# Operands of the FP4 quantisation in PSUM, its two halves interleaved across sequences, and one step of it on ScalarE, in the last stage of a six-stage decoder kernel

## The chip, the cores and the metric

The kernel runs on one core of a Trainium2 chip. The metric is device time of the whole launch in microseconds (us). Three runs of the kernel before gave 3589.93, 3590.36 and 3594.74 us; the median is 3590.36 us. A verdict on the changed kernel is a comparison with this one.

## The reference, cut to what matters

The program is a decoder of two layers on 64 sequences of 128 tokens with 128 features, in float32. The change touches the last stage, `_L1_ffn_ref`, and in it the quantisation:

```python
def fp4_quant_dequant(x):                      # blocks of 16 along the last dim
    xb = x.reshape(shape[:-1] + (shape[-1] // BLOCK, BLOCK))
    scale = jnp.max(jnp.abs(xb), axis=-1, keepdims=True) / 6.0
    scale = jnp.maximum(scale, jnp.float32(1e-12))
    xn = xb / scale
    idx = jnp.searchsorted(_MID, jnp.abs(xn))
    q = _GRID[idx] * jnp.sign(xn) * scale
...
gate = fp4_linear(x, w_gate)                   # 128 -> 352, input and weight quantised
y = fp4_linear(x, w_up)                        # 128 -> 352
h = jax.nn.silu(gate) * y
return fp4_linear(h, w_down)                   # 352 -> 128, h quantised again
...
x = x + _L1_ffn_ref(_layernorm(x, axis=-1), ...)
```

## The kernel before

The six stages run one after the other with barriers between them. All of `X` (64 sequences, tokens on the partitions) stays in SBUF. The last stage, `stage_fp4_ffn`, first quantises and transposes the three weights (`fp4_weights`), then passes over the 64 sequences. The order on each engine is written out by hand: every engine has a function `step(b, p, last)`, `over_sequences` calls it for b = 0 to 65, and semaphores join the engines. `inside(b)` is true for 0 to 63.

For one sequence the work is this. DVE takes the statistics of the layer norm (`norm_statistics`, `norm_moments`), POOL makes the reciprocal root (`norm_rsqrt`), DVE writes the normalised tile `ln.xn` (`norm_apply`). The quantisation is seven DVE operations in a chain (`fp4_step`, k = 0 to 6): block maximum, scale, reciprocal, `v` = x/scale, `power` (the exponent bits of v), `magic` (a constant that rounds v to its grid when added and subtracted), `sum` = v + magic. POOL does the last two (`fp4_round`): sum - magic, and that times the scale, which is `q`. There are two sets of buffers, `fx` for the input (128 columns) and `fh` for h (352 columns).

PE's `up` transposes `fx.q` into `pm`; ACT copies that to `xT`; PE multiplies it into `pg` (gate) and `pu` (up). ACT's `gate` makes `gated` = silu(pg), and DVE's `product` makes h = pu * gated. PE's `down` transposes `fh.q` into `ph` (three pieces), ACT's `copy_hT` copies them to `hT` in two instructions, PE multiplies them into `py`, and DVE's `residual` adds `py` to X.

In one step PE does `up(b + 2)`, then `down(b - 1)`; ACT does `copy_xT(b + 2)`, `gate(b + 2)`, `copy_hT(b - 1)`. Each engine takes its instructions in this order. DVE does the input's quantisation of b + 3 and that of h of b, instruction by instruction in turn, with the other small operations between them.

Of the kernel before, what the change touches and what calls it, by code (L numbers as in the profile page):

```python
# [2172 lines left out]
class Fp4Buffers:  # L2173


    def __init__(self, mem, name, n):
        nb = n // QB
        self.amax = mem.sbuf(f"{name}_amax", [128, nb])
        self.scale = mem.sbuf(f"{name}_scale", [128, 2, nb])
        self.rscale = mem.sbuf(f"{name}_rscale", [128, nb])  # L2180
        self.v = mem.sbuf(f"{name}_v", [128, n])
        self.power = mem.sbuf(f"{name}_power", [128, n])
# [17 lines left out]
def fp4_step(dve, f, x, b, p, k):  # L2200


    if k == 0:
        if due(b - 1):
            dve.wait_ge(f.q_done, b - 1)
        op = dve.tensor_reduce(f.amax[:], blocks(x), AX.X, ALU.max, apply_absolute_value=True)  # L2206
    else:
        dve.wait_ge(f.steps, FP4_STEPS * b + k)
    if k == 1:
        op = dve.tensor_scalar(f.scale[:, p], f.amax[:], 1.0 / 6.0, 1e-12, ALU.mult, ALU.max)  # L2210
    if k == 2:
        op = dve.reciprocal(f.rscale[:], f.scale[:, p])  # L2212
    if k == 3:
        op = dve.tensor_tensor(blocks(f.v[:]), blocks(x), per_block(f.rscale[:]), ALU.mult)  # L2214
    if k == 4:
        op = dve.tensor_scalar(f.power[:].bitcast(U32), f.v[:].bitcast(U32), EXPONENT_BITS, None, ALU.bitwise_and)  # L2216
    if k == 5:
        op = dve.tensor_scalar(f.magic[:, p], f.power[:], 1.0, FP4_MAGIC, ALU.max, ALU.mult)  # L2218
    if k == 6:
# [4 lines left out]

def fp4_round(eng, f, b, p, q_read):
# [22 lines left out]
def stage_fp4_ffn(nc, X, w, consts, tiles):  # L2248

    with ExitStack() as ctx:  # L2250
# [26 lines left out]
        with nc.Block() as block:  # L2277
# [10 lines left out]
            def _(pe):  # L2288
                def up(b, p):
# [305 lines left out]
```

## Time and profile before

| | |
|---|---|
| median of 3 runs | 3590.36 us |
| profiled execution, its time | 3575.12 us |
| profiled execution, its span | 3573.3 us |
| last stage, from its first DVE operation | 3192.7 us of the span to the end |
| first and last transpose of the regular steps | 3233.7 and 3547.0 us |

The busy shares of the page are means over six stages that differ; PE is busy 89% of the whole span, DVE 72%, ACT 63%, POOL 43%. For the change only the last stage counts. A line of the timeline gives start, duration, engine, source line, operation, output and inputs, and in brackets how long the engine sat idle before it and what ended that. The granted TensorE clock is a share of 2.4 GHz: 0.50 is the lower level (1.2 GHz), 1.00 the upper one.

### The profile page before, as it was taken

What the parts mean: (1) busy time and instruction counts of PE and PEld (TensorE: products, weight loads), DVE (VectorE), ACT (ScalarE), POOL (GpSimd) and SP (SyncE); (2) the same over time, 40 slices, a digit from 0 to 9 for tenths busy, and PEclk for the clock granted to TensorE, in tenths of its full rate; (3) what the DMA queues carried; (4) which work ended last, traced back from release to release, by engine and by line L of the source; (5) the groups of instructions that cost most, each with busy time, mean ns of one, the idle gap of its engine ahead of it and who ended that gap; (6) DMA issues with size and microseconds to landing.
All of it is one profiled execution on the core that took longest, in us unless ns stands there. A gap on an engine that the chain in (4) does not pass through costs nothing. (4 is left out here: it accounts for less than half of the span.)

```text
span 3573.3 us, 97672 instructions
## 1 busy us (share of the span) xinstructions
PE 3189.5 (89%) x27357; PEld 2323.9 (65%) x27357; DVE 2583.1 (72%) x8325; ACT 2243.1 (63%) x8816; POOL 1543.9 (43%) x2512
## 2 busy tenths in 40 slices
PE   8999999899999999999999995888997999977676
PEld 4665666677777777777777774665674666654444
DVE  7888888577777777777777774115666888879997
ACT  6888888565666566656665663335776999972221
POOL 6888888111111111111111110005655777756665
PEclk9999999899999999999999998999998999987966
DMA  4000000100000000000000000320000000000000
GB/s 140 0 0 0 0 0 0 74 5 7 7 7 7 6 7 7 7 7 6 7 7 6 7 5 26 85 79 25 17 15 5 6 5 5 5 3 6 12 12 18
DMA packets 80620, 57.47 MB, mean 16 GB/s; under 512 B 24801, under 2 KB 74413, under 8 KB 80160
## 3 DMA queue, kind: packets, MB, share of 16 engines
q1 hardware_dynamic: 76192, 45.27, 4.4%
q0 software_dynamic: 4096, 8.16, 0.7%
q8 instruction: 160, 2.62, 0.3%
q14 instruction: 172, 1.41, 0.1%
HBM read 32.67 MB, written 20.97 MB: 15 GB/s over the span
## 5 line engine op out<-in xcount | busy, mean ns | idle before, releaser
L895 DVE COPY b_prT<-b_tr 128x512 f32<-128x512 f32 x512 | 351.0, 686 | 310.5 <-PE b_tr L785 259.2
L1120 ACT ACTIVATE b_pr<-b_sc,b_low 128x205 f32<-128x205 f32 x1024 | 430.8, 430 | 64.2 <-DVE b_low L871 32.6
L1178 POOL TENSOR_TENSOR b_ln_var<-b_ln_mean_var,all_eps 128x1 f32<-128x1 f32 x64 | 12.1, 189 | 997.8 <-DVE b_ln_mean_var L140 997.8
L785 PE MATMUL b_tr<-all_ident,b_pn 128*128 128x128 f32 x2048 | 321.9, 280 | 80.2 <-DVE b_prT L895 54.4
L478 ACT ACTIVATE a_pr<-a_sc,a_low 128x128 f32<-128x128 f32 x1024 | 364.2, 381 | 37.1 <-POOL a_pn L522 26.2
L886 DVE TENSOR_SCALAR b_pn<-b_pr,b_rec 128x205 f32<-128x205 f32 x1024 | 300.0, 335 | 55.4
L785 PEld LDWEIGHTS b_tr<-all_ident,b_pn 128*128 128x128 f32 x2048 | 224.7, 141 | 173.8 <-issue 133.7
L2085 ACT ACTIVATE f_pr<-f_sc,f_low 128x77 f32<-128x77 f32 x1024 | 319.0, 335 | 11.1 <-DVE f_low L1976 3.0
L513 POOL TENSOR_TENSOR a_kx<-a_qk,w_hsel 128x512 f32<-128x512 f32 x256 | 291.8, 1151 | 2.4 <-DVE a_qk L349 2.4
L265 PE MATMUL a_sc<-a_kx,a_qk 128*128 128x512 f32 x512 | 262.9, 595 | 0.0
L871 DVE TENSOR_REDUCE b_low<-b_sc 128x4 f32<-128x820 f32 x256 | 256.1, 1001 | 9.3 <-PE b_sc L773 9.3
L773 PE MATMUL b_sc<-b_kT,b_q 64*128 64x205 f32 x2048 | 247.3, 359 | 0.0
L478 ACT ACTIVATION_READ_ACCUMULATOR a_pr<-a_sc,a_low 128x1 f32 x1024 | 226.3, 221 | 0.0
L2085 ACT ACTIVATION_READ_ACCUMULATOR f_pr<-f_sc,f_low 128x1 f32 x1024 | 221.6, 216 | 0.0
L802 PE MATMUL b_pm<-b_prT,b_vt 128*64 128x128 f32 x2048 | 212.8, 285 | 7.0 <-issue 5.1
L276 PEld LDWEIGHTS a_tr<-all_ident,a_pn 128*128 128x128 f32 x1024 | 127.7, 141 | 135.0 <-issue 126.6
L1120 ACT ACTIVATION_READ_ACCUMULATOR b_pr<-b_sc,b_low 128x1 f32 x1024 | 208.8, 204 | 0.0
L802 PE MATMUL b_pm<-b_prT,b_vm 128*64 128x128 f32 x2048 | 200.8, 273 | 0.0
L487 ACT ACTIVATE a_prT<-a_tr 128x512 f32<-128x512 f32 x256 | 155.1, 606 | 68.0 <-PE a_tr L276 68.0
L367 DVE TENSOR_REDUCE a_low<-a_sc 128x4 f32<-128x512 f32 x256 | 173.4, 677 | 30.8 <-PE a_sc L265 30.3
L773 PEld LDWEIGHTS b_sc<-b_kT,b_q 64*128 64x128 f32 x2048 | 166.2, 186 | 43.7 <-issue 40.6
L1129 ACT ACTIVATE b_oT<-b_pm 128x256 f32<-128x256 f32 x256 | 97.7, 381 | 130.5 <-PE b_pm L802 129.1
(289 smaller groups left out, 8810.8 us busy)
## 6 DMA issues: line engine op xcount, KB each, us to landing
scratch_x<-b_zeros SPq DMA_DIRECT2D x12, 512.0 KB, 5.0
e_xr<-scratch_x SPq DMA_DIRECT2D x24, 256.0 KB, 2.9
scratch_y<-e_yr SPq DMA_DIRECT2D x24, 256.0 KB, 2.4
all_X<-in_x SPq DMA_DIRECT2D x8, 512.0 KB, 6.9
e_w<-in_e_w SPq DMA_DIRECT2D x16, 256.0 KB, 2.9
out_x<-all_X SPq DMA_DIRECT2D x8, 512.0 KB, 3.2
w_mask<-in_mask SPq DMA_DIRECT2D x1, 2464.0 KB, 9.0
b_cT<-in_ctxT SPq DMA_DIRECT2D x32, 77.0 KB, 1.9
```

What stands on the lines that cost most here:

```text
L265: pe.matmul(sc[:, u % 2], qk[:, p, 0], kx[:, p, u], start=False, stop=True).then_inc(scored, 1)
L367: dve.tensor_reduce(low[:, u % 2], sc[:, u % 2].rearrange("p (g k) -> p g k", g=NG), AX.X, ALU.min).then_inc(low_found, 1)
L478: op = act.activation(pr[:, u % 2, g], sc[:, u % 2, 128 * g:128 * g + 128], ACT.Exp, bias=low[:, u % 2, g:g + 1], scale=-1.0, accum_out=su ...
L513: pool.tensor_tensor(kx[:, p, u], qk[:, p, 1].unsqueeze(1).broadcast_to([128, NG, 128]), hsel[:, NG * u:NG * u + NG].unsqueeze(2).broadcas ...
L773: last = pe.matmul(sc[:, j % 2, h, KN * i:KN * i + KN], q[r, p, 2 * j + i], kT[r, p, 2 * j + i], start=True, stop=True, tile_position=(XD ...
L785: last = pe.transpose(tr[:, o:o + 128], pn[:, j % 2, 2 * i + h, 128 * t:128 * t + 128], consts.ident[:])
L802: last = pe.matmul(po[XD * h:XD * h + XD, 128 * i:128 * i + 128], v[:, p, f:f + XD], prT[:, j % 2, i, h, t], start=t == 0, stop=t == 1, ti ...
L871: dve.tensor_reduce(low[:, j % 2].rearrange("p (i h) -> p h i", h=2), sc[:, j % 2, :, 0:2 * KN].rearrange("p h (i k) -> p h i k", i=2), AX ...
L886: op = dve.tensor_scalar(pn[:, j % 2, g, 0:KN], pr[:, j % 2, g, 0:KN], rec[:, j % 2, g:g + 1], None, ALU.mult)
L895: dve.tensor_copy(prT[:, j % 2, i].rearrange("p h t q -> p (h t q)"), tr[:]).then_inc(prT_made, 1)
L1120: op = act.activation(pr[:, j % 2, g, 0:KN], sc[:, j % 2, h, KN * i:KN * i + KN], ACT.Exp, bias=low[:, j % 2, g:g + 1], scale=-1.0, accum_ ...
L2085: op = act.activation(pr[:, u % 2, g], sc[:, u % 2, CK * g:CK * g + CK], ACT.Exp, bias=low[:, u % 2, g:g + 1], scale=-1.0, accum_out=sums[ ...
```

## The change

`Fp4Buffers` gets its operands from outside. The stage's `pg` shrinks from two PSUM banks to one, and two banks, `pfx` and `pfh`, are taken for DVE alone. The block maximum and its reciprocal (`t`) and `v` lie there, for `fx` also `power`; `scale`, `magic`, `sum` and the input `x` stay in SBUF. For `fh` (and for the weights) step k = 5 moves to ACT as two instructions, `fp4_magic`: max(power, 1) * M becomes relu(power * M - M), then + M. The old step k = 6 is now `fp4_sum`; for `fh` DVE does it one step later. `norm_apply` leaves DVE: POOL also makes `minus_mean` and `shift`, and ACT writes `ln.xn` (`normalise`). PE and ACT now do `up`, `copy_xT` and `gate` for b + 1 in place of b + 2, the product stands in the same step as its quantisation, and the prologue quantises two inputs in place of three.

```diff
@@ -2166,25 +2166,27 @@
...
 
 class Fp4Buffers:
 
 
-    def __init__(self, mem, name, n):
-        nb = n // QB
-        self.amax = mem.sbuf(f"{name}_amax", [128, nb])
+
+    def __init__(self, mem, name, v, t, power=None):
+        n, nb = v.shape[1], t.shape[1]
+        self.v, self.t = v, t
+        self.on_act = power is None
...
-        self.v = mem.sbuf(f"{name}_v", [128, n])
...
         self.q = mem.sbuf(f"{name}_q", [128, 2, n])
@@ -2201,32 +2203,60 @@
...
     if k == 0:
+        if due(b):
+            dve.wait_ge(f.steps, f.n * b)
+        op = dve.tensor_reduce(f.t, blocks(x), AX.X, ALU.max, apply_absolute_value=True)
+    else:
+        dve.wait_ge(f.steps, f.n * b + k)
+    if k == 1:
         if due(b - 1):
             dve.wait_ge(f.q_done, b - 1)
-        op = dve.tensor_reduce(f.amax[:], blocks(x), AX.X, ALU.max, apply_absolute_value=True)
+        op = dve.tensor_scalar(f.scale[:, p], f.t, 1.0 / 6.0, 1e-12, ALU.mult, ALU.max)
+    if k == 2:
+        op = dve.reciprocal(f.t, f.scale[:, p])
+    if k == 3:
+        if due(b):
+            dve.wait_ge(f.sum_done, b)
+        op = dve.tensor_tensor(blocks(f.v), blocks(x), per_block(f.t), ALU.mult)
+    if k == 4:
+        if f.on_act and due(b):
+            dve.wait_ge(f.magic_done, 2 * b)
+        op = dve.tensor_scalar(f.power.bitcast(U32), f.v.bitcast(U32), EXPONENT_BITS, None, ALU.bitwise_and)
...
+        op = dve.tensor_scalar(f.magic[:, p], f.power, 1.0, FP4_MAGIC, ALU.max, ALU.mult)
+    op.then_inc(f.steps, 1)
+
+
+def fp4_magic(act, f, consts, b, p):
+
+    act.wait_ge(f.steps, f.n * b + f.n)
+    if due(b - 1):
+        act.wait_ge(f.round_done, b - 1)
+    act.activation(f.magic[:, p], f.power, ACT.Relu, bias=consts.magic[:, 0:1], scale=FP4_MAGIC)\
+        .then_inc(f.magic_done, 1)
+    act.wait_ge(f.magic_done, 2 * b + 1)
+    act.activation(f.magic[:, p], f.magic[:, p], ACT.Identity, bias=consts.magic[:, 1:2]).then_inc(f.magic_done, 1)
+
+
+def fp4_sum(dve, f, b, p):
+
+    if due(b - 1):
+        dve.wait_ge(f.round_done, b - 1)
+    if f.on_act:
+        dve.wait_ge(f.magic_done, 2 * b + 2)
     else:
-        dve.wait_ge(f.steps, FP4_STEPS * b + k)
...
-        op = dve.scalar_tensor_tensor(out=f.sum[:, p], in0=f.v[:], scalar=FP4_SHRINK, in1=f.magic[:, p],
-                                      op0=ALU.mult, op1=ALU.add)
-    op.then_inc(f.steps, 1)
+        dve.wait_ge(f.steps, f.n * b + f.n)
+    dve.scalar_tensor_tensor(out=f.sum[:, p], in0=f.v, scalar=FP4_SHRINK, in1=f.magic[:, p], op0=ALU.mult,
+                             op1=ALU.add).then_inc(f.sum_done, 1)
@@ -2259,7 +2289,7 @@
         h = mem.sbuf("h", [128, GI])
         hT = mem.sbuf("hT", [128, 3, 128])
         pm = mem.psum("pm", [128, 512])
-        pg = mem.psum("pg", [128, 2, 512])
+        pg = mem.psum("pg", [128, 512])
         pu = mem.psum("pu", [128, 2, 512])
         ph = mem.psum("ph", [128, 512])
         py = mem.psum("py", [128, 512])
...
         y_made, y_added, stored = mem.sem("y_made"), mem.sem("y_added"), mem.sem("stored")
-        fx, fh = Fp4Buffers(mem, "fx", D), Fp4Buffers(mem, "fh", GI)
+        pfx = mem.psum("pfx", [128, 512])
+        pfh = mem.psum("pfh", [128, 512])
+        fh = Fp4Buffers(mem, "fh", pfh[:, 0:GI], pfh[:, GI:GI + GI // QB])
+        fx = Fp4Buffers(mem, "fx", pfx[:, 0:D], pfx[:, 2 * D:2 * D + D // QB], pfx[:, D:2 * D])
@@ -2294,7 +2330,9 @@
                     if due(b - 1):
                         pe.wait_ge(h_done, b - 1)
                     pe.wait_ge(xT_copied, b + 1)
-                    pe.matmul(pg[:, p, 0:GI], xT[:], wT[:, 0], start=True, stop=True)
+                    if due(b):
+                        pe.wait_ge(gated_done, b)
+                    pe.matmul(pg[:, 0:GI], xT[:], wT[:, 0], start=True, stop=True)
                     pe.matmul(pu[:, p, 0:GI], xT[:], wT[:, 1], start=True, stop=True).then_inc(gu_made, 1)
 
...
 
                 def step(b, p, last):
-                    if inside(b + 2):
-                        up(b + 2, p)
+                    if inside(b + 1):
+                        up(b + 1, 1 - p)
                     if inside(b - 1):
                         down(b - 1, 1 - p)
 
...
             @block.scalar
             def _(act):
+                def normalise(b, p):
+                    if due(b - 1):
+                        act.wait_ge(fx.steps, fx.n * (b - 1) - 2)
+                    act.wait_ge(shift_done, b + 1)
+                    act.activation(ln.xn[:, p], X[:, b], ACT.Identity, bias=shift[:, p:p + 1],
+                                   scale=ln.rstd[:, p:p + 1]).then_inc(ln.xn_done, 1)
+
                 def copy_xT(b):
                     if due(b):
                         act.wait_ge(gu_made, b)
@@ -2333,7 +2377,7 @@
                     if due(b - 1):
                         act.wait_ge(h_done, b - 1)
                     act.wait_ge(gu_made, b + 1)
-                    act.activation(gated[:, p], pg[:, p, 0:GI], ACT.Silu).then_inc(gated_done, 1)
+                    act.activation(gated[:, p], pg[:, 0:GI], ACT.Silu).then_inc(gated_done, 1)
 
                 def copy_hT(b):
                     if due(b):
@@ -2344,22 +2388,28 @@
                     act.activation(hT[0:GI - 256, 2], ph[0:GI - 256, 256:384], ACT.Copy).then_inc(hT_copied, 1)
 
                 def step(b, p, last):
-                    if inside(b + 2):
-                        copy_xT(b + 2)
-                        gate(b + 2, p)
+                    if inside(b + 1):
+                        copy_xT(b + 1)
+                    if inside(b + 3):
+                        normalise(b + 3, 1 - p)
+                    if inside(b + 1):
+                        gate(b + 1, 1 - p)
+                    if inside(b):
+                        fp4_magic(act, fh, consts, b, p)
                     if inside(b - 1):
                         copy_hT(b - 1)
 
-                for b in (0, 1):
-                    copy_xT(b)
-                    gate(b, b)
+                for b in range(3):
+                    normalise(b, b % 2)
+                copy_xT(0)
+                gate(0, 0)
                 over_sequences(act, step, **steps)
...
+                    if due(b):
@@ -2367,52 +2417,78 @@
                     dve.wait_ge(y_made, b + 1)
                     dve.tensor_tensor(X[:, b], py[:, 0:128], X[:, b], ALU.add).then_inc(y_added, 1)
 
+                def x_step(b, p, k):
+                    if inside(b):
+                        fp4_step(dve, fx, ln.xn[:, p], b, p, k)
+
+                def h_step(b, p, k):
+                    if inside(b):
+                        fp4_step(dve, fh, h[:], b, p, k)
+
                 def step(b, p, last):
 
+                    if inside(b + 2):
+                        dve.wait_ge(ln.xn_done, b + 3)
+                    x_step(b + 2, p, 0)
+                    if inside(b):
+                        product(b, p)
+                    x_step(b + 2, p, 1)
+                    if inside(b):
+                        dve.wait_ge(h_done, b + 1)
+                    h_step(b, p, 0)
+                    x_step(b + 2, p, 2)
+                    if inside(b - 1):
+                        fp4_sum(dve, fh, b - 1, 1 - p)
+                    for k in range(1, 4):
+                        h_step(b, p, k)
+                        x_step(b + 2, p, k + 2)
+                    h_step(b, p, 4)
+                    if inside(b + 2):
+                        fp4_sum(dve, fx, b + 2, p)
                     if inside(b + 4):
                         norm_statistics(dve, ln, X[:, b + 4], b + 4, p)
-                    for k in range(FP4_STEPS):
-                        if k == 0 and inside(b + 3):
-                            dve.wait_ge(ln.xn_done, b + 4)
-                        if inside(b + 3):
-                            fp4_step(dve, fx, ln.xn[:, 1 - p], b + 3, 1 - p, k)
-                        if k == 0 and inside(b):
-                            dve.wait_ge(h_done, b + 1)
-                        if inside(b):
-                            fp4_step(dve, fh, h[:], b, p, k)
-                        if k == 1 and inside(b + 4):
-                            norm_moments(dve, ln, p)
-                        if k == 2 and inside(b - 2):
-                            residual(b - 2)
-                    if inside(b + 1):
-                        product(b + 1, 1 - p)
+                    if inside(b - 2):
+                        residual(b - 2)
                     if inside(b + 4):
-                        norm_apply(dve, ln, X[:, b + 4], b + 4, p)
+                        norm_moments(dve, ln, p)
...
             @block.gpsimd
             def _(pool):
+                def norm(b, p):
+                    if due(b - 1):
+                        pool.wait_ge(ln.xn_done, b - 1)
+                    pool.wait_ge(ln.moments_done, b + 1)
+                    pool.tensor_tensor(ln.var_eps[:, p:p + 1], ln.mv[:, p, 1:2], consts.eps[:, 0:1], ALU.add)\
+                        .then_inc(ln.eps_added, 1)
+                    pool.tensor_tensor(minus_mean[:, p:p + 1], ln.mv[:, p, 0:1], consts.minus_one[:, 0:1], ALU.mult)
+                    pool.wait_ge(ln.eps_added, b + 1)
+                    pool.tensor_tensor(ln.rstd[:, p:p + 1], ln.var_eps[:, p:p + 1], consts.minus_half[:, 0:1], ALU.pow)\
+                        .then_inc(ln.rstd_done, 1)
+                    pool.wait_ge(ln.rstd_done, b + 1)
+                    pool.tensor_tensor(shift[:, p:p + 1], minus_mean[:, p:p + 1], ln.rstd[:, p:p + 1], ALU.mult)\
+                        .then_inc(shift_done, 1)
+
                 def step(b, p, last):
-                    if inside(b + 4):
-                        norm_rsqrt(pool, ln, consts, b + 4, p)
                     if inside(b + 3):
-                        fp4_round(pool, fx, b + 3, 1 - p, xT_made)
-                    if inside(b):
-                        fp4_round(pool, fh, b, p, hT_made)
-
-                for b in range(4):
-                    norm_rsqrt(pool, ln, consts, b, b % 2)
-                    if b < 3:
+                        norm(b + 3, 1 - p)
+                    if inside(b - 1):
+                        fp4_round(pool, fh, b - 1, 1 - p, hT_made)
+                    if inside(b + 2):
+                        fp4_round(pool, fx, b + 2, p, xT_made)
+
+                for b in range(3):
+                    norm(b, b % 2)
+                    if b < 2:
                         fp4_round(pool, fx, b, b % 2, xT_made)
                 over_sequences(pool, step, **steps)
...
+                for k in range(fp4.n):
                     fp4_step(dve, fp4, raw[:, n], n, n % 2, k)
+                fp4_sum(dve, fp4, n, n % 2)
...
+                fp4_magic(act, fp4, consts, n, n % 2)
                 act.wait_ge(made, n + 1)
```

ACT, one step of the regular loop, before. `all_magic` is the small constant tile with -M and M; `g_` stands for the last stage.

```order
L2329 REGISTER_ALU
L2330 ACTIVATE g_xT<-g_pm 128x128
L2336 ACTIVATE g_gated<-g_pg 128x352
L2342 ACTIVATE g_hT<-g_ph 128x256
L2344 ACTIVATE g_hT<-g_ph 96x128
```

And now, the same step (ISA and REGISTER_ALU rows are waits and the thresholds of waits):

```order
L2374 ACTIVATE g_xT<-g_pm 128x128
L2365 ISA
L2366 REGISTER_ALU
L2367 ISA
L2367 ACTIVATE g_ln_xn<-all_X,g_shift,g_ln_rstd 128x128
L2380 ACTIVATE g_gated<-g_pg 128x352
L2234 ISA
L2237 ACTIVATE g_fh_magic<-g_fh_power,all_magic 128x352
L2239 ISA
L2240 ACTIVATE g_fh_magic<-g_fh_magic,all_magic 128x352
L2386 ACTIVATE g_hT<-g_ph 128x256
L2388 ACTIVATE g_hT<-g_ph 96x128
```

Between `g_gated` and `g_hT` stand two instructions on `g_fh_magic` of the sequence in work, and between `g_xT` and `g_gated` one that writes `g_ln_xn` of a sequence two further on.

DVE, the end of the chains in one step of the loop, before:

```order
L2208 REGISTER_ALU
L2218 TENSOR_SCALAR g_fx_magic<-g_fx_power 128x128
L2208 REGISTER_ALU
L2218 TENSOR_SCALAR g_fh_magic<-g_fh_power 128x352
L2208 REGISTER_ALU
L2220 SCALAR_TENSOR_TENSOR g_fx_sum<-g_fx_v,g_fx_magic 128x128
L2208 REGISTER_ALU
L2220 SCALAR_TENSOR_TENSOR g_fh_sum<-g_fh_v,g_fh_magic 128x352
L2362 REGISTER_ALU
L2364 TENSOR_TENSOR g_h<-g_pu,g_gated 128x352
L156 TENSOR_SCALAR g_ln_xn<-all_X,g_ln_mean_var,g_ln_rstd 128x128
```

And now, the same stretch:

```order
L2216 RECIPROCAL g_pfx<-g_fx_scale 128x8
L2246 REGISTER_ALU
L2248 ISA
L2251 SCALAR_TENSOR_TENSOR g_fh_sum<-g_pfh,g_fh_magic 128x352
L2210 REGISTER_ALU
L2214 TENSOR_SCALAR g_fh_scale<-g_pfh 128x22
L2210 REGISTER_ALU
L2220 TENSOR_TENSOR g_pfx<-g_ln_xn,g_pfx 128x128
L2210 REGISTER_ALU
L2216 RECIPROCAL g_pfh<-g_fh_scale 128x22
L2210 REGISTER_ALU
L2224 TENSOR_SCALAR g_pfx<-g_pfx 128x128
```

The second constant of the 352-column chain is gone from DVE, its sum has moved to near the step's start and belongs to the sequence before, and `g_ln_xn` is no longer written here.

## Rows read from the trace of the kernel before

**Rows 1.** Windows: us, busy of PE, PEld, DVE, ACT, POOL, granted clock, DMA

```profile
3234.00:3550.00 316.00, 224.78 (x834) 142.10 (x833) 301.54 (x1123) 72.90 (x240) 209.57 (x353) 0.79 0.04 12
3326.00:3388.00 62.00, 38.04 (x174) 24.58 (x174) 60.64 (x229) 14.34 (x49) 43.03 (x73) 0.97 0.03 8
```

**Rows 2.** Timeline, PE and ACT in one step at the upper clock level

```profile
3362.82 0.33 PE L2293 MATMUL g_pm<-all_ident,g_fx_q 128*128 128x128 f32 x1 [0.92 <-POOL g_fx_q L2234]
...
3363.61 0.83 PE L2297 MATMUL g_pg<-g_wT,g_xT 128*128 128x352 f32 x2 [0.46 <-ACT g_xT L2330]
...
3365.13 0.46 ACT L2336 ACTIVATE g_gated<-g_pg 128x352 f32<-128x352 f32 x1 [1.66 <-PE g_pu L2298]
...
3365.49 0.38 ACT L2342 ACTIVATE g_hT<-g_ph 128x256 f32<-128x256 f32 x1
...
3366.08 0.94 PE L2311 MATMUL g_py<-g_wdT,g_hT 128*128 128x128 f32 x6 [0.72 <-ACT g_hT L2344]
...
3368.06 0.32 PE L2293 MATMUL g_pm<-all_ident,g_fx_q 128*128 128x128 f32 x1 [1.04 <-POOL g_fx_q L2234]
```

**Rows 3.** Timeline, PE and ACT in one step at the lower clock level

```profile
3400.73 0.42 PE L2293 MATMUL g_pm<-all_ident,g_fx_q 128*128 128x128 f32 x1
...
3401.61 1.51 PE L2297 MATMUL g_pg<-g_wT,g_xT 128*128 128x352 f32 x2 [0.46 <-ACT g_xT L2330]
...
3404.39 0.46 ACT L2336 ACTIVATE g_gated<-g_pg 128x352 f32<-128x352 f32 x1 [2.93 <-PE g_pu L2298]
...
3405.03 0.38 ACT L2342 ACTIVATE g_hT<-g_ph 128x256 f32<-128x256 f32 x1 [0.18 <-PE g_ph L2305]
...
3405.63 1.65 PE L2311 MATMUL g_py<-g_wdT,g_hT 128*128 128x128 f32 x6 [0.69 <-ACT g_hT L2344]
...
3407.07 0.42 PE L2293 MATMUL g_pm<-all_ident,g_fx_q 128*128 128x128 f32 x1
```

**Rows 4.** Timeline, DVE and POOL in one step

```profile
3362.01 0.53 DVE L2364 TENSOR_TENSOR g_h<-g_pu,g_gated 128x352 f32<-128x352 f32 x1
...
3362.45 0.40 DVE L156 TENSOR_SCALAR g_ln_xn<-all_X,g_ln_mean_var,g_ln_rstd 128x128 f32 x1
...
3363.73 0.79 POOL L2234 TENSOR_TENSOR g_fh_q<-g_fh_rounded,g_fh_scale 128x352 f32<-128x352 f32 x1
3363.83 0.72 DVE L2210 TENSOR_SCALAR g_fh_scale<-g_fh_amax 128x22 f32<-128x22 f32 x1
...
3367.10 0.52 DVE L2364 TENSOR_TENSOR g_h<-g_pu,g_gated 128x352 f32<-128x352 f32 x1
```

**Rows 5.** Tiles: instructions, ns min/median/max, first and last start

```profile
L2210 DVE TENSOR_SCALAR g_fh_scale<-g_fh_amax x64: 166/721/727, 3223.9 to 3555.3; 128x22 f32<-128x22 f32 x64
...
L2230 POOL TENSOR_TENSOR g_fx_rounded<-g_fx_sum,g_fx_magic x64: 453/671/677, 3212.0 to 3545.8; 128x128 f32<-128x128 f32 x64
...
L2293 PE MATMUL g_pm<-all_ident,g_fx_q x60: 274/328/421, 3233.7 to 3547.0; 128*128 128x128 f32 x60
```

**Rows 6.** Groups by line and shape: busy us, mean ns, idle before

```profile
L1095 ACT ACTIVATE b_xT<-b_pj,w_gain 128x128 f32<-128x128 f32 x64 | 29.2, 457 | 12.8 <-PE b_pj L734 12.8
...
L2330 ACT ACTIVATE g_xT<-g_pm 128x128 f32<-128x128 f32 x64 | 17.7, 277 | 117.7 <-PE g_pm L2293 117.7
...
L895 DVE COPY b_prT<-b_tr 128x512 f32<-128x512 f32 x512 | 351.0, 686 | 310.5 <-PE b_tr L785 259.2 <-issue 39.2
...
L902 DVE TENSOR_SCALAR b_kT<-b_ck 128x616 f32<-128x616 f32 x64 | 30.2, 471 | 1.5 <-ACT b_ck L1103 1.5
```

**Rows 7.** Timeline, weights and first sequences of the stage

```profile
3194.86 0.36 DVE L2218 TENSOR_SCALAR h_w_magic<-h_w_power 128x384 f32<-128x384 f32 x1
...
3206.61 0.49 ACT L2452 ACTIVATE g_wdT<-h_pt 128x384 f32<-128x384 f32 x1 [3.91 <-PE h_pt L2441]
...
3212.96 0.47 PE L2293 MATMUL g_pm<-all_ident,g_fx_q 128*128 128x128 f32 x1 [6.39 <-POOL g_fx_q L2234]
...
3217.14 0.47 PE L2293 MATMUL g_pm<-all_ident,g_fx_q 128*128 128x128 f32 x1 [0.62 <-POOL g_fx_q L2234]
```

More of the change, by code:

```diff
@@ L2211, in fp4_step @@
[L2211 to L2219, printed above, removed]
-        op = dve.scalar_tensor_tensor(out=f.sum[:, p], in0=f.v[:], scalar=FP4_SHRINK, in1=f.magic[:, p],
-                                      op0=ALU.mult, op1=ALU.add)
@@ L2228, in fp4_round @@
         eng.wait_ge(f.q_done, b)
-    eng.wait_ge(f.steps, FP4_STEPS * b + FP4_STEPS)
+    eng.wait_ge(f.sum_done, b + 1)
     eng.tensor_tensor(f.rounded[:], f.sum[:, p], f.magic[:, p], ALU.subtract).then_inc(f.round_done, 1)
@@ L2360, in product @@
                 def product(b, p):
-                    if due(FP4_STEPS * b):
-                        dve.wait_ge(fh.steps, FP4_STEPS * b)
+                    if due(b):
+                        dve.wait_ge(fh.steps, fh.n * b)
                     dve.wait_ge(gated_done, b + 1)
@@ L2394, in _ @@
                     norm_moments(dve, ln, b % 2)
-                    norm_apply(dve, ln, X[:, b], b, b % 2)
-                    if b < 3:
+                    if b < 2:
                         dve.wait_ge(ln.xn_done, b + 1)
-                        for k in range(FP4_STEPS):
-                            fp4_step(dve, fx, ln.xn[:, b % 2], b, b % 2, k)
-                product(0, 0)
+                        for k in range(fx.n):
+                            x_step(b, b, k)
+                        fp4_sum(dve, fx, b, b)
                 over_sequences(dve, step, **steps)
@@ L2429, in _ @@
             for n in range(3):
-                for k in range(FP4_STEPS):
+                for k in range(fp4.n):
                     fp4_step(dve, fp4, raw[:, n], n, n % 2, k)
+                fp4_sum(dve, fp4, n, n % 2)
                 fp4_round(dve, fp4, n, n % 2, made)
@@ L2464, in __init__ @@
         self.minus_half = mem.sbuf("minus_half", [128, 1])
+        self.minus_one = mem.sbuf("minus_one", [128, 1])
+        self.magic = mem.sbuf("magic", [128, 2])
         self.gate = mem.sbuf("gate", [128, B])
@@ L2505, in _ @@
                 dve.memset(consts.minus_half[:], -0.5).then_inc(const_set, 1)
+                dve.memset(consts.minus_one[:], -1.0)
+                dve.memset(consts.magic[:, 0:1], -FP4_MAGIC)
+                dve.memset(consts.magic[:, 1:2], FP4_MAGIC)
                 dve.memset(placed[-1][1][:], 0.0).then_inc(const_set, 1)
```

21 lines of the change are left out of this document (13 added, 8 removed).

## The prediction

> **What bounds the kernel now.** I read the profile in this order: the windows of the last stage, the timeline of PE and ACT in one step at either clock level, the timeline of DVE and POOL, then single groups for prices. The first regular transpose `g_pm` starts at 3233.7, the 60th at 3547.0 [rows 5]: 59 steps in 313.3 us, 5.31 us each. DVE is busy for 301.54 of 316 us there, PE for 224.78, POOL for 209.57, ACT for 72.90, and the granted clock is 0.79 on average [rows 1]. So DVE looks like the bound, but a second one lies close beneath it.
>
> The first bound is DVE's own step: `g_h` starts at 3362.01 and again at 3367.10, 5.09 us apart; seen from PE in the same stretch it is 5.24 us [rows 2, 4]; 5.17 on average. PE waits then: 0.92 us before `g_pm`, for `g_fx_q` [rows 2].
>
> The second is a ring of PE and ACT. Each takes its instructions in written order, so one step of PE follows the other through ACT: `g_pm`, copy to `g_xT`, `g_pg` and `g_pu`, `g_ph`, copies to `g_hT`, `g_py`, next `g_pm`. At the upper level its pieces are, between starts [rows 2]: `g_pm` to `g_pg` 0.79 (0.74 where `g_pm` didn't have to wait; I take that), `g_pg` to `g_gated` 1.52, `g_gated` to `g_hT` 0.36, `g_hT` to `g_py` 0.59, and from `g_py` on to a `g_pm` that waits for nothing 0.77, my estimate from the 0.94 us of `g_py` less the overlap. Sum 3.98 us, 1.19 us below DVE's. At the lower level the whole ring can be read off: 3400.73 to 3407.07, 6.34 us, with no wait before `g_pm` [rows 3]. There `g_gated` to `g_hT` takes 0.64, since `g_ph` is late. So before the change the lower level is the only thing that makes PE the bound, and DVE's slack swallows part of it.
>
> **The change on DVE.** Four terms, all against 5.17.
> - `g_fh_scale` has 22 columns and takes 0.721 us in the median, 0.166 at least [rows 5]. It starts at 3363.83, just after POOL's `g_fh_q` at 3363.73, and ends with it: 3364.55 against 3364.52 [rows 4]. In the new kernel its source is in PSUM. If that frees it, it goes to about 0.18: -0.54.
> - `g_ln_xn` leaves DVE: 0.40 [rows 4] less the 0.08 by which neighbours overlap: -0.32.
> - the 352-column `magic` leaves DVE: 0.36 for 384 columns [rows 7], 0.33 for 352, less overlap: -0.25.
> - against it, three operations now read PSUM (two of 128 columns, one of 352). From PSUM a copy of 512 columns takes 0.686, from SBUF a one-source operation of 616 columns takes 0.471 [rows 6]. That is about 1 ns a column against 0.5, so +0.07, +0.07, +0.18: +0.32.
> New step of DVE: 5.17 - 0.54 - 0.32 - 0.25 + 0.32 = 4.4 us. No row shows DVE writing PSUM. If nothing of the wait for POOL goes it is 4.9, and if the six results written to PSUM cost 0.05 each beside that, 5.2; if they cost nothing and more latency is hidden by the interleaving, 4.2. I take 4.4.
>
> The first term can be set beside a rule: in the Trainium skill, "SBUF — State Buffer", "Who interferes with whom", DVE in a two-port mode or with two SBUF inputs and GpSimd lock one shared pair of ports for a whole instruction. By that rule POOL gains too, `g_fx_rounded` falling to its least time; without it the DVE step would be 4.9. Neither end reaches the bound that follows.
>
> **The change in the ring.** ACT's step is now `g_xT`, `g_ln_xn`, `g_gated`, `g_fh_magic`, `g_fh_magic`, `g_hT`. The two `g_fh_magic` stand ahead of `g_hT`; behind `g_hT` waits PE's `g_py`, and behind `g_py` on PE the next `g_pm`. So they are in the ring, once each step.
> - One of them: 352 columns cost 0.46 in `g_gated` [rows 2]. They take their bias from a column of SBUF; `b_xT`, with scale and bias so, takes 0.457 against 0.277 of `g_xT` [rows 6], so 0.09 for one. 0.46 + 0.09 = 0.55; with SBUF as source I take 0.57. Bounds: 0.46 (the column is free) and 0.64 (one column costs all 0.18).
> - The second waits for the first's result: 0.57 + 0.05 for the semaphore (my estimate: `g_pm`'s end at 3363.15 to `g_xT` and on to `g_pg` leaves about as much at each hand-over), then `g_hT` follows 0.57 - 0.10 after its start, as it follows `g_gated` 0.36 after it with 0.46. From `g_gated` to `g_hT`: 0.36 + 0.62 + 0.47 = 1.45.
> - Ring at the upper level: 3.98 - 0.36 + 1.45 = 5.07 us (bounds 4.85 and 5.2). At the lower: 6.34 - 0.64 + 1.45 = 7.15 us (6.9 and 7.3).
> What is queued behind: does anything feed the ring late? The first `g_fh_magic` needs `power` of h. DVE starts `g_h` when `g_gated` is done, and `power` is done about 3.4 us later (its step of 4.4 less what stands outside: the input's sum, two norm operations, the residual and the input's first maximum, some 0.2 each); the next `g_gated` ends a ring later, 5.07. So it is ready, with 1.6 us to spare. `g_ln_xn` on ACT runs while PE does `g_pg` and `g_pu`: hidden (ACT idles 1.66 us there). POOL's two extra one-column operations (some 0.2 us each) take it to about 4 us a step, under 5.07. So DVE, freed, waits: some 0.7 us a step, before `g_h`. PE's waits for `g_fx_q` vanish, and its wait for `g_hT` grows from 0.72 to about 1.8 us.
>
> **The clock.** Since the ring is now the bound at both levels, each stretch at the lower one counts in full. 0.79 granted means a share of 0.42 of the time at the lower level and 0.58 at the upper. Steps per us: 0.58/5.07 + 0.42/7.15 = 0.173, so 5.78 us a step. Against 5.31: +0.47 x 59 = +27.7 us. Bounds: at the upper level throughout (before, 62 us ran at 0.97 [rows 1]) 5.07, -14 us; at the lower level throughout 7.15, +109 us.
>
> **The ends.** Each of three weights: `magic` off DVE, -0.40 with its wait; on ACT two of 0.49 + 0.09 [rows 7] and three semaphores, +1.3; `power` from PSUM +0.2: +1.1, x3 = +3.3. Prologue: transposes there are 4.2 us apart [rows 7], one sequence fewer, -4.2; the two others longer by about 0.9 each (ACT and POOL in place of `g_ln_xn`, two operations reading PSUM): -2.4. Tail: the last sum waits for ACT, +0.8. Together +1.7.
>
> **Sum.** 27.7 + 1.7 = +29.4 us on the profiled execution's 3575.12 (span 3573.3 and 1.8 around it). The median of the three runs lies 15.2 above that execution; I carry the difference over: 3590.4 + 29.4, rounded to 3620 us. A difference under 0.2% (7 us) can't be told from none.
>
> **The rivals.**
> - DVE stays the bound and its gain comes through: then the ring must be shorter than I have it, or PE must pass `g_py`. The step would be 4.4 at the upper level; mixed with slack as now (5.31 against 5.17), 4.5: -0.8 x 59 = -48, +1.7: 3544 us. For it: DVE is busy 301.54 of 316 us. Against it: the order of ACT's instructions, which leaves no way round. 0.10.
> - The ring, but the clock stays up nearly throughout: 5.07 to 5.4 a step, -14 to +7 us with the ends. For it: 0.97 over 62 us. Against: PE is busy no more than before. Chance 0.20, half of it faster by over 0.2%, half within.
> - The ring, with the clock mostly down: a share of 0.7 at the lower level gives 6.4 a step, +64 us with the ends, 0.9 gives 6.9, +94. For it: the engine's longest idle piece in a step grows from 0.92 to 1.8 us. The Trainium skill, "TensorE: Matmul & The Clock Gate", "Part 1: The HAM clock gate", calls the throttled state the default, released by activity; by that rule longer holes would hold it down. Chance 0.16, from 3656 us up.
> - That forecast itself, 5.4 to 6.4 a step: 0.54.
>
> Chances: faster 0.10 + 0.10 = 0.20, same 0.10, slower 0.54 + 0.16 = 0.70. The range that should hold 8 in 10 goes from 3576 (upper level throughout) to 3680 (a share of about 0.87 at the lower level); the likeliest case's own is 3597 to 3656.
>
> **What would show it.** `g_gated` to `g_hT` in ACT's timeline 1.3 to 1.6 us apart; PE idle about 1.8 us before `g_py`, for `g_hT`; no wait of `g_pm` for `g_fx_q`; DVE idle before `g_h`, with `g_gated` as releaser, and busy for under 90% of a window; `g_fh_scale` near 0.18 us; steps of 5.07 at clock 1.0 and of 7.15 at 0.5. It is wrong if steps of 4.5 us appear, or if `g_hT` follows `g_gated` by less than 1.2 us, or if DVE still has no idle time.

## The result and the profile after

The kernel after takes 3642.84 us (median of 4 runs, 3636.55 to 3644.81) against 3592.55 for the kernel before in the same comparison: ratio 1.0135, 95% interval 1.0116 to 1.0154, so 1.4% slower. Its profiled execution has a span of 3634.4 us, 61.1 above that of before; that execution of before lay 17 us below its median, the one of after 6 below.

Windows of the kernel after, the regular steps of the last stage (columns as in [rows 1]), and its waits there (engine, line, waited for, us in total, times, longest):

```profile
3246.00:3609.00 363.00, 241.28 (x829) 149.31 (x830) 256.09 (x999) 159.81 (x412) 208.29 (x465) 0.73 0.03 10
```

```profile
PE g_py L2349 <- ACT g_hT L2388: 97.0, 60, 2.0
DVE g_h L2414 <- ACT g_gated L2380: 90.3, 59, 2.8
```

DVE, busy for 95% of the stretch before [rows 1], is now busy for 71% and waits for `g_gated`; PE waits for `g_hT` in each step. The timeline of the kernel after, one step:

```profile
3301.39 0.94 PE L2349 MATMUL g_py<-g_wdT,g_hT 128*128 128x128 f32 x6 [1.75 <-ACT g_hT L2388]
...
3302.16 0.27 PE L2329 MATMUL g_pm<-all_ident,g_fx_q 128*128 128x128 f32 x1
...
3302.85 1.51 PE L2335 MATMUL g_pg<-g_wT,g_xT 128*128 128x352 f32 x2 [0.41 <-issue]
...
3305.63 0.46 ACT L2380 ACTIVATE g_gated<-g_pg 128x352 f32<-128x352 f32 x1 [2.40 <-PE g_pu L2336]
3305.99 0.58 ACT L2237 ACTIVATE g_fh_magic<-g_fh_power,all_magic 128x352 f32<-128x352 f32 x1
3306.20 0.53 DVE L2414 TENSOR_TENSOR g_h<-g_pu,g_gated 128x352 f32<-128x352 f32 x1 [1.92 <-ACT g_gated L2380]
3306.60 0.59 ACT L2240 ACTIVATE g_fh_magic<-g_fh_magic,all_magic 128x352 f32<-128x352 f32 x1
...
3307.10 0.36 ACT L2386 ACTIVATE g_hT<-g_ph 128x256 f32<-128x256 f32 x1
...
3307.68 0.94 PE L2349 MATMUL g_py<-g_wdT,g_hT 128*128 128x128 f32 x6 [1.50 <-ACT g_hT L2388]
...
3308.45 0.27 PE L2329 MATMUL g_pm<-all_ident,g_fx_q 128*128 128x128 f32 x1
```

`g_gated` to `g_hT` is 1.47 us. This step (6.29 us) began at the lower clock (`g_pg` 1.51 us, as in [rows 3]) and ended at the upper (`g_py` 0.94, as in [rows 2]). Read over the whole stretch, a step between two `g_pm` is 5.02 to 5.08 us where all of it is at the upper level, 7.10 to 7.16 where all is at the lower (five steps), and something between in most of them; the 59 regular steps take 6.146 us on average, 5.309 before.

Where the 61.1 us are: 59 x 0.837 = 49.4 in the regular steps. Of the rest, 2.9 come ahead of the stage's first DVE operation (3192.7 before, 3195.6 after), where nothing was changed; 4.0 lie between it and the first `g_pm` (20.2 and 24.2), 6.2 from there to the fifth, where the regular steps begin (20.8 and 26.95), and the tail is 1.3 shorter.

### The profile page after: what moved, and what is told of

It is laid out like the page before. It is cut to its first block and busy times, and to the rows that moved or that the text cites. A ratio compares the mean times of both kernels' runs of the same rounds, so it can differ in the third digit from the quotient of the medians.

```text
span 3634.4 us, 98538 instructions
## 1 busy us (share of the span) xinstructions
PE 3205.7 (88%) x27357; PEld 2330.3 (64%) x27357; DVE 2538.3 (70%) x8197; ACT 2346.1 (65%) x9014; POOL 1543.7 (42%) x2640
```

## The experiments

Each was compared with the kernel before on its own chip (medians 3587 to 3588 us), and ratios are to that.

**1 and 2. The order on ACT.** The theory is the ring: two magic operations between `g_gated` and `g_hT`. One rival is that the PSUM operands or the alternating order slow DVE, another that the time goes with the share of the lower clock whatever the order. The first kernel moves one block:

```diff
-                    if inside(b):
-                        fp4_magic(act, fh, consts, b, p)
                     if inside(b - 1):
                         copy_hT(b - 1)
+                    if inside(b):
+                        fp4_magic(act, fh, consts, b, p)
```

> The changed kernel with one edit on ACT: `copy_hT(b - 1)` stands ahead of `fp4_magic(b)`. Ring theory (the two instructions on `g_fh_magic` stand between `g_gated` and `g_hT`, and PE's `g_py` and next `g_pm` wait behind them): `g_hT` follows `g_gated` by 0.4 us again at the upper clock level and 0.65 at the lower, the ring falls back to 3.98 and 6.34 us, DVE's own step of about 4.4 us becomes the bound at the upper level; about 3575 us (3545 to 3590). Rival one (DVE's PSUM operands and interleaved order cost the time): nothing comes back, 3635 to 3645. Rival two (only the share of time at the lower clock level matters, whatever the order): the time goes with the granted clock of the stage, and `g_gated` to `g_hT` explains nothing.

Measured: 3580.27 us, ratio 0.9981 [0.9968, 0.9994]. All of the loss is gone, by order alone, so the first rival is out. The second is not: the granted clock of the regular steps is 0.89 here, against 0.73, and experiment 5 takes it up. `g_hT` does not follow `g_gated` by 0.4 us as expected, but mostly by 1.34, since it now waits for `g_ph`, and most steps take 4.97 us, not the 4.4 to 4.6 that a free DVE would allow. The timeline of this kernel shows why:

```profile
3301.67 0.52 DVE L2251 SCALAR_TENSOR_TENSOR g_fh_sum<-g_pfh,g_fh_magic 128x352 f32<-128x352 f32 x1 [0.45 <-ACT g_fh_magic L2240]
...
3302.34 0.93 POOL L2260 TENSOR_TENSOR g_fh_rounded<-g_fh_sum,g_fh_magic 128x352 f32<-128x352 f32 x1 [1.26 <-DVE g_fh_sum L2251]
...
3303.41 0.78 POOL L2264 TENSOR_TENSOR g_fh_q<-g_fh_rounded,g_fh_scale 128x352 f32<-128x352 f32 x1
...
3304.32 0.54 PE L2343 MATMUL g_ph<-all_ident,g_fh_q 128*128 128x128 f32 x3 [0.85 <-POOL g_fh_q L2264]
...
3304.96 0.38 ACT L2386 ACTIVATE g_hT<-g_ph 128x256 f32<-128x256 f32 x1 [0.93 <-PE g_ph L2343]
...
3305.40 0.58 ACT L2237 ACTIVATE g_fh_magic<-g_fh_power,all_magic 128x352 f32<-128x352 f32 x1
...
3306.01 0.59 ACT L2240 ACTIVATE g_fh_magic<-g_fh_magic,all_magic 128x352 f32<-128x352 f32 x1
...
3306.64 0.52 DVE L2251 SCALAR_TENSOR_TENSOR g_fh_sum<-g_pfh,g_fh_magic 128x352 f32<-128x352 f32 x1 [0.54 <-ACT g_fh_magic L2240]
```

Each row releases the next, from `g_fh_sum` to `g_fh_sum`, 4.97 us: behind `g_hT`, the magic pair waits for the sum of the sequence ahead to pass POOL and PE. A second ring takes the place of the first. The other kernel puts the pair ahead of the gate:

```diff
+                    if inside(b):
+                        fp4_magic(act, fh, consts, b, p)
                     if inside(b + 1):
                         gate(b + 1, 1 - p)
-                    if inside(b):
-                        fp4_magic(act, fh, consts, b, p)
```

> The changed kernel with one edit on ACT: `fp4_magic(b)` stands ahead of `gate(b + 1)`, in the 1.6 to 2.8 us in which ACT waits for `g_pu`. Ring theory: at the lower clock level the ring is 6.34 us again, since the two instructions are hidden there. But now a loop through DVE forms: `g_gated` to `g_h`, 3.4 us to `power`, 1.2 us for the two instructions, then the next `g_gated` 0.5: about 5.15 us a step at either level. So near the kernel before: 3585 to 3605 us. Rival (DVE's PSUM operands cost the time): 3635 to 3645.

Measured: 3578.46 us, 0.9979 [0.9962, 0.9996], 5.12 us a step; the time is 6.5 us below its range, the step as expected.

**3. The delay in the kernel before.** Two ACT operations of 128x352 on data of their own, the second waiting for the first, between `gate` and `copy_hT` of the kernel before. DVE fills their tile once ahead of the sequences; nothing else changes.

```diff
+                    if inside(b):
+                        if due(b):
+                            act.wait_ge(spent, 2 * b)
+                        spend(b)
                     if inside(b - 1):
                         copy_hT(b - 1)
```

> The kernel before, with two ACT instructions of 128x352 from SBUF to SBUF (the second waits for the first, on tiles that nothing else reads) between `gate` and `copy_hT`, and nothing else. Ring theory: the ring becomes 5.07 us at the upper level and 7.15 at the lower, DVE's own step stays 5.17, so 3615 to 3650 us, most of the change's loss or more. Rival (the loss comes from DVE, PSUM or POOL): ACT has idle time to spare, 3588 to 3598.

Measured: 3633.07 us, 1.0128 [1.0106, 1.0150], almost exactly what the whole change costs (1.0135). Windows of this kernel's regular steps (6.10 us each):

```profile
3236.00:3596.00 360.00, 236.20 (x831) 146.62 (x831) 304.65 (x1118) 131.91 (x354) 207.94 (x353) 0.74 0.04 10
```

Its steps are 5.06, 7.15 or between, its clock 0.74, and DVE has neither PSUM operands nor a new order. So a delay of this size in this place makes, alone, a loss of this size: that is shown.

**4. The PSUM operands in the kernel before.** The block maximum, its reciprocal and `v` of both quantisations lie in one PSUM bank; `power` stays in SBUF, the order as before.

```diff
-        fx, fh = Fp4Buffers(mem, "fx", D), Fp4Buffers(mem, "fh", GI)
+        pq = mem.psum("pq", [128, 512])
+        fx = Fp4Buffers(mem, "fx", D, pq[:, 0:D + D // QB])
+        fh = Fp4Buffers(mem, "fh", GI, pq[:, D + D // QB:D + D // QB + GI + GI // QB])
```

> The kernel before, with block maximum, its reciprocal and `v` of both quantisations in one PSUM bank, and nothing else (order, ACT and POOL as before; `power` and `magic` stay in SBUF). If the waits of DVE for POOL are what these operands remove: `g_fh_scale` falls from 0.72 to 0.18 us, the two `power` rise by 0.07 and 0.18, DVE's step from 5.17 to about 4.85; 3572 to 3585 us, as the lower clock level holds part of the gain back. If writing PSUM costs DVE about as much as the waits did: 3590 to 3600.

Measured: 3575.28 us (9 runs), 0.9970 [0.9957, 0.9982]. Tiles of the kernel with the bank (ns min/median/max), against [rows 5]:

```profile
L2210 DVE TENSOR_SCALAR g_fh_scale<-g_pq x64: 179/180/182, 3223.4 to 3551.7; 128x22 f32<-128x22 f32 x64
...
L2230 POOL TENSOR_TENSOR g_fx_rounded<-g_fx_sum,g_fx_magic x64: 454/457/460, 3211.3 to 3542.0; 128x128 f32<-128x128 f32 x64
```

0.72 fell to 0.18 and 0.67 to 0.46: DVE's scale and POOL's subtraction both lose their waits. With the Trainium skill's rule that DVE and GpSimd lock shared ports against each other ("SBUF — State Buffer", "Who interferes with whom") these two rows agree.

The time is in its range, but DVE's step is not 4.85 us as expected. At the upper level steps come in pairs, such as 5.57 and 4.81, 5.19 on average, no shorter than the 5.17 of before. The `power` operations, reading PSUM, cost 0.25 more together, and part of the wait for POOL has only moved. In the regular steps `g_ln_xn`, still on DVE and on SBUF operands, takes 0.70 on average against 0.43, and in 29 of the 59 it lasts until POOL's next operation is done:

```profile
3448.13 1.08 DVE L156 TENSOR_SCALAR g_ln_xn<-all_X,g_ln_mean_var,g_ln_rstd 128x128 f32 x1
...
3448.20 0.93 POOL L2230 TENSOR_TENSOR g_fh_rounded<-g_fh_sum,g_fh_magic 128x352 f32<-128x352 f32 x1
```

What was gained goes with the clock: over the whole span the nine runs were granted 0.958 to 0.962, the 24 of before 0.945 to 0.958. Why it is higher was not tested. In the kernel after ACT writes `g_ln_xn`, and no DVE operation there shows such a wait.

**5. The clock by itself.** With the ring shown, its frequency at the lower level stays open. Six transposes of the identity, which nobody reads, fill part of PE's wait for `g_hT` (they stand in `down`, behind `g_ph`; the expectation's place is a slip):

```diff
                     last.then_inc(hT_made, 1)
+                    for _ in range(6):
+                        pe.transpose(pm[:, 128:256], consts.ident[:], consts.ident[:])
```

> The kernel after, with six more TensorE transposes of the identity into an unused part of the bank pm, behind each up projection; results unchanged. They keep TensorE busy in the time in which it waits for copy_hT behind the two magic operations. Theory: the step of the kernel after is a ring through ScalarE with 5.02 us at the upper clock and 7.10 to 7.16 at the lower, and what the prediction got wrong is how often the lower one is granted (its share of time came to about 0.56 instead of 0.42), because TensorE idles longer in each step. Then the fill raises the granted clock from 0.73 to 0.85 or more, the mean step falls from 6.15 to 5.1 to 5.6, and the time falls by 30 to 60 us to 3580 to 3615. Rival: the clock does not follow the hole; the fillers lie in idle time or make it a little longer, clock at 0.70 to 0.76, 3635 to 3665 us.

Measured: 3578.31 us, 0.9976 [0.9966, 0.9986], against 1.0135 of the kernel after, some 57 us less by the ratios (and 1.7 below its range), though PE has more to do. Windows and one timeline row of the filled kernel:

```profile
3246.00:3555.00 309.00, 215.62 (x1205) 157.29 (x1203) 259.34 (x1012) 162.46 (x419) 211.94 (x473) 0.97 0.04 12
```

```profile
3302.81 0.94 PE L2351 MATMUL g_py<-g_wdT,g_hT 128*128 128x128 f32 x6 [1.16 <-ACT g_hT L2390]
```

The ring is still there (PE still waits 1.16 us for `g_hT`, steps are 5.02 and 5.08, with four of 6.2 to 6.3 among 59), but at clock 0.97 in place of 0.73. The ring alone, at the upper level, costs nothing against DVE's 5.17 of before; nearly all of the loss is time at the lower level, and the idle time in the ring brings that on. So the rival left over from experiment 1 is half right: the time does go with the clock, and the order on ACT is what moved the clock.

The same for the kernel before, four transposes behind each `g_py`, in its wait for `g_fx_q`:

```diff
                     last.then_inc(y_made, 1)
+                    for _ in range(4):
+                        pe.transpose(pm[:, 128:256], consts.ident[:], consts.ident[:])
```

> The kernel before, with four TensorE transposes of the identity into an unused part of pm behind each g_py, where TensorE waits for the next g_fx_q; results unchanged. Four of them are some 0.55 us by the rate of e5_fill_pe_hole (0.82 for six), in a wait of 0.92. Theory: the 6.34 us steps of before are TensorE's ring at the lower clock, which its idle time brings on, and all other steps are VectorE's at about 5.17. Then the clock of the stretch rises from 0.79 to 0.9 or more, the 6.34 us steps go, the mean step falls from 5.31 to 5.1 to 5.2 and the time by 5 to 13 us: ratio 0.9964 to 0.9986. Rival: the low stretches come from the lead of the first steps and not from the idle time, and stay: ratio 0.999 to 1.004.

```profile
3237.00:3545.00 308.00, 213.74 (x1059) 143.63 (x1058) 296.85 (x1115) 70.13 (x236) 208.85 (x350) 0.95 0.04 12
```

Measured: 3573.30 us, 0.9951 [0.9934, 0.9967]; the clock rose from 0.79 to 0.95, and the regular steps are 5.11 and 5.24 with few others. The gain is somewhat above the range that was expected. Both filled, the kernel after is at 0.9976 (3578.3 us) and the kernel before at 0.9951 (3573.3), so the change still costs about a quarter of a per cent. With the clock up it is no loss in the steps: 59 x (5.147 - 5.226) = -4.7 us in the regular steps, against longer ends.

**6. Opening the second ring.** The first experiment's kernel, with the magic constants of h made on DVE in one operation (`power` in SBUF):

```diff
-                    if inside(b):
-                        fp4_magic(act, fh, consts, b, p)
...
                     h_step(b, p, 4)
+                    h_step(b, p, 5)
```

> The first experiment's kernel (copy_hT ahead of the magic constants on ScalarE) with the second quantisation's magic constants made on VectorE again (one operation in place of two on ScalarE, power in SBUF). Theory: at 4.97 us the first experiment's step is a loop in which the magic pair queues behind copy_hT, which waits for the sum of the step ahead through POOL and TensorE. Without the pair on ScalarE the loop is open: the step is what VectorE needs, its 4.36 us of the first experiment plus 0.26 for the magic operation, 4.6 to 4.85 us, and the time falls by 12 to 30 us against the first experiment, to 3550 to 3568. Rival: the step of about 5 us is POOL's latency or the clock and not this loop: then it stays at 4.95 to 5.2 and the time at 3575 to 3590.

Measured: 3588.33 us, 1.0011 [0.9999, 1.0022]: slower than the first experiment and 20 us above its range; it is the time of its rival (3575 to 3590), which named POOL's latency or the clock. In its trace upper-level steps come in pairs of 4.46 and 5.57 or 4.82 and 5.21, 5.015 on average, and four stretches of it hold steps of 6.3 us or slightly more at the lower level. Two things were missed: DVE's gaps, and the clock (0.79 in its regular steps, 0.89 in the first experiment). Filled with the six transposes:

> The kernel of e7_h_magic_on_dve with six more TensorE transposes behind the transposes of g_fh_q, as in e5_fill_pe_hole. In e7 pairs of steps at the upper clock add up to 10.03 us, 5.015 for one, with VectorE busy for 4.72 of it and some 0.3 in gaps between its instructions, and runs of steps at the lower clock take 6.30 to 6.36 each. Theory: e7 missed its forecast because of these runs, which its idle TensorE brings on, and because VectorE's gaps had been left out of the estimate. Then the filled kernel has steps of 5.0 to 5.1 throughout, a clock of 0.95 or more and 3566 to 3577 us. Rival: something other than the clock slows e7, and it stays within 4 us of 3588.

```profile
3252.00:3547.00 295.00, 216.69 (x1186) 144.99 (x1186) 277.03 (x1059) 103.97 (x294) 209.20 (x466) 1.00 0.04 13
```

Measured: 3567.01 us, 0.9934 [0.9918, 0.9951]. DVE is busy for 277.03 / 59 = 4.70 us of a 4.99 us step, and 0.29 are gaps; it shows no wait for another engine there, so here DVE is the bound.

**7. The ramp.** `copy_xT(0)` goes ahead of the third `normalise` on ACT, once on the kernel of 6 and once on the kernel after:

```diff
-                for b in range(3):
-                    normalise(b, b % 2)
+                normalise(0, 0)
+                normalise(1, 1)
                 copy_xT(0)
+                normalise(2, 0)
                 gate(0, 0)
```

> The kernel of e7_h_magic_on_dve with the ramp changed: on ScalarE copy_xT of sequence 0 stands ahead of the third normalise instead of behind it. Theory: the steps are those of e7, and the first up projection comes some 5 us sooner, so the time is 2 to 6 us below that of e7. Rival: the ramp is set by VectorE, which makes three sequences' statistics and two quantisations in it, and not by that queue: within 1 us of e7.

> The kernel after with the ramp alone changed: on ScalarE copy_xT of sequence 0 stands ahead of the third normalise instead of behind it. In the trace of after g_pm of sequence 0 was ready at 3219.82 and its g_xT was copied at 3226.08, behind the third normalise, and the second g_pm came 9.07 us after the first. Theory: this wait is most of what the ends cost beyond the forecast, and TensorE's chain gains 3 to 6 us: 3634 to 3641 us, with the steps as in after. Rival: the ring is fed by VectorE's work on the first sequences and nothing is gained: within 1.5 us of after.

Measured: 3585.20 us, 0.9998 [0.9986, 1.0010], and 3634.67 us, 1.0130 [1.0109, 1.0151]. The intervals overlap with those of the kernels without the edit (1.0011 and 1.0135), so the times decide nothing. The traces do: from the first `g_pm` to the fifth it is 22.8 in place of 26.1 us, and 24.1 in place of 26.95.

**8. Both rings cut.** One magic operation ahead of `copy_hT`, one behind it (`between` is `copy_hT(b - 1)`), first alone:

```diff
     act.activation(f.magic[:, p], f.power, ACT.Relu, bias=consts.magic[:, 0:1], scale=FP4_MAGIC)\
         .then_inc(f.magic_done, 1)
+    between()
     act.wait_ge(f.magic_done, 2 * b + 1)
```

> The kernel after with one edit on ScalarE: the two magic operations of a sequence are taken apart, the first stays ahead of copy_hT, the second goes behind it. Theory: both loops found so far shorten by one magic operation, the ring through TensorE from 5.02 to about 4.42 us at the upper clock and from 7.13 to about 6.5 at the lower, and the loop through VectorE and POOL from 4.97 to about 4.4. VectorE (4.36 busy and 0.3 in gaps, 4.65 to 4.75) then sets the steps at the upper clock. The clock of the stretch lies between those of before and of the first experiment, 0.79 to 0.9, so the mean step is 4.8 to 5.2 and the time 3558 to 3583 us. Rival: the ring of after is not made of the magic operations one by one, only their order as a pair counts: then step and time come out as in the first experiment (4.97 to 5.12, about 3580).

Measured: 3564.49 us, 0.9927 [0.9909, 0.9945]; upper-level steps alternate 4.46 and 4.61, lower ones are 6.48 and 6.54, as the ring less one operation gives. Then with the fill of 5 and the ramp of 7:

> The kernel of e12_split_magic with six more TensorE transposes behind the transposes of g_fh_q, as in e5_fill_pe_hole, and copy_xT of sequence 0 ahead of the third normalise, as in e9_after_early_xT. It is the version that the experiments point to. Theory: the clock stays at 0.95 or more, every step is VectorE's 4.65 to 4.8 us, and the time is 3548 to 3562 us, below both kernels. Rival: the fillers, 0.82 us in a hole that the split has shortened by 0.6, delay g_py, or another loop holds the step at 4.97 to 5.1: 3567 to 3580 us.

```profile
3244.00:3512.00 268.00, 216.29 (x1181) 144.57 (x1182) 250.82 (x998) 156.65 (x413) 208.66 (x466) 1.00 0.05 14
```

```profile
PE g_py L2352 <- ACT g_hT L2391: 2.0, 11, 0.3
```

Measured: 3540.51 us (3538.48 to 3544.41), 0.9867 [0.9851, 0.9884]: 1.3% faster than the kernel before, by the ratios 2.6% than the one after, and below its range by 7.5 us. The second row is a line of its waits: `g_py` hardly waits on PE any more, 2.0 us in all. DVE is busy for 94% of the stretch, and a step is 4.54 us, where 4.65 to 4.8 were expected.

## Why the prediction came out as it did

The direction and the mechanism held, and the time lies in the range of the likeliest case, but the forecast of +29.4 us fell short of the +50 (medians) and +61 (profiles). By the profiles 31.7 us are missing: 21.7 in the regular steps, 7.2 in the ends, 2.9 ahead of the stage.

- **The ring's size**, right: 5.07 and 7.15 us forecast, 5.02 to 5.08 and 7.10 to 7.16 measured; `g_gated` to `g_hT` 1.45 and 1.47; one magic operation 0.57 against 0.58 and 0.59. The ring of before, 3.98 by the sum, also shows itself: behind stretches at the lower level its trace has single steps of 3.97 and 3.98 us.
- **The share of the lower clock**, mis-sized, and with the way it falls within a step most of the miss. The prediction carried the 0.42 of before (0.79 granted) into the new ring. Measured are 0.73 granted, a share of 0.54: 0.46 / 5.05 + 0.54 / 7.13 = 0.167 steps per us, 6.0 us a step against 5.78, 13 us over 59 steps. Counted are 6.146, nearly 9 us more. The sum spread the lower level evenly over a step, and it does not lie evenly. In the step shown above it falls on PE's busy part (columns as in [rows 1]):

```profile
3303.00:3306.00 3.00, 3.00 (x7) 1.64 (x7) 1.13 (x6) 0.60 (x3) 2.28 (x7) 0.50 0.00 0
3306.00:3309.00 3.00, 1.22 (x8) 0.81 (x7) 2.80 (x12) 1.77 (x6) 0.93 (x1) 0.99 0.00 0
```

That step lost 1.2 of the 2.1 us between the levels, though its clock is 0.73 in the mean. In a step that is wholly at the lower level PE is busy for 5.19 of 7.10 us, 73%, in one wholly at the upper for 2.79 of 5.02, 56%. Read in half microseconds over the whole stretch, it is busy for 83% of the time at the lower level and for 47% at the upper. So the lower level falls on PE's work more than on its waits, and only the work is longer for it: `g_pg` 1.51 against 0.83, while ACT's `g_gated` takes 0.46 at either level [rows 2, 3]. The prediction named the longer hole as its third rival, and held the share fixed in its forecast. Experiments 3 and 5 show that share and hole belong together; how one sets the other is not shown. The rule that it took there from the Trainium skill, "TensorE: Matmul & The Clock Gate", "Part 1: The HAM clock gate", agrees with them.
- **DVE's step**: 4.4 forecast, 4.54 measured where it is the bound (experiment 8), hidden in the kernel after. The wait for POOL did go: `g_fh_scale` is at 0.17, and 0.181 at most. The three PSUM reads cost 0.29 together, 0.32 were put down: `g_fh_power` 0.525 in the median against 0.330, `g_fx_magic` 0.284 against 0.214, `g_fx_power` 0.237 against 0.214. What was too small is the gaps: 5.17 with DVE busy for 60.64 of 62 us [rows 1] left 0.11 a step, and in experiment 8 they are 4.54 less 4.25 busy, 0.29.
- **DVE's wait before `g_h`**: 0.7 forecast; 90.3 / 59 = 1.5 measured, since the mean step is longer; in the filled kernel, nearly all at the upper level, it is 0.66 and 0.20 in turn. PE's wait for `g_hT`, 1.8 forecast, is mostly 1.50 to 1.81.
- **The ends**: +1.7 forecast, +8.9 measured within the stage. The weights were right: 5.30 and 5.37 us between two of them against 4.18 and 4.24, so +1.1 each. The prologue was wrong, -2.4 forecast, about +6.9 measured: one sequence fewer ahead of the loop doesn't save it, it moves it into the first steps, and ACT's `copy_xT(0)` stands behind the third `normalise`, which waits for a mean that DVE and POOL make late:

```profile
3225.68 0.49 ACT L2367 ACTIVATE g_ln_xn<-all_X,g_shift,g_ln_rstd 128x128 f32<-128x128 f32 x1 [4.33 <-POOL g_shift L2478]
3226.08 0.26 ACT L2374 ACTIVATE g_xT<-g_pm 128x128 f32<-128x128 f32 x1
```

These two rows of the kernel after follow a `g_pm` of 3219.82, and `g_pg` then starts after 6.09 us of waiting. The edit of experiment 7 takes back 3 us of it; the rest of the prologue's miss was not taken apart. The tail was forecast at +0.8 and came out at -1.3.

The 2.9 us ahead of the stage were not forecast and belong to no edit: over the profiled executions here the stage's start wanders from 3192.0 to 3203.5.

## What to carry to other kernels

Before work is moved to an engine that looks idle, list what that engine does between receiving from the busy engine and handing back to it: two operations of 0.6 us on an ACT that is busy for 23% of the stretch made this change cost 1.4%; with the same two split around the hand-over it is 0.7% faster than the kernel before. Where TensorE waits in every step, carry no granted clock over from the old kernel; size the new hole, price the step at both levels, and, in the hole, try matmuls that nobody reads. And after a ring is cut, look for the next one: here it lay 0.05 us below the first.

## What the runs showed of the hardware beyond what was expected

- Work on TensorE that nobody reads sped up the kernel after by some 57 us and the kernel before by 0.5%. Which part of the idle time brings the clock down is open: in the regular steps of the first experiment PE is busy for 67% at clock 0.89, in those of experiment 6 for 72% at 0.79.
- `v` of 352 columns, with its scale and its result in PSUM, takes DVE 0.514 against 0.512 us. Reading PSUM costs something for one-source operations (0.525 against 0.330), while `g_fh_sum`, with two sources, stays at 0.51. With source and result both in PSUM, `power` of 128 columns takes 0.237, from PSUM to SBUF (experiment 4) 0.282.
- The runs of the kernel before spread over 3579.0 to 3596.7 us on the chip of its filled form (7 runs), those of the filled form over 3567.9 to 3573.7 (4 runs). On another chip, with 24 runs of the kernel before, the fastest (3573.7) was granted 0.958 over the whole span and the slowest (3597.9) 0.945. That the clock makes this spread is likely, but was not tested by itself.
- A wait for POOL can move when its operands do: with `v` and the scales in PSUM but `g_ln_xn` still on DVE and in SBUF, that operation took up to 1.08 us, 0.47 at most before (experiment 4).
